# A four-layer graph network on one core: the first layer's means transposed as tile pairs, the order of two layers, and passes joined with their index tables loaded a layer ahead

## The edit

1. **Sage0's means in pairs.** DVE writes the means densely, so that 128 columns hold two tiles. `turn(c)` makes two transposes, into one half of `ps[4]` for even c, the other for odd c. Tile 0 of a pair comes out in the upper partitions, tile 1 in the lower; ACT evacuates each in a piece of 64x256. The own features go to the other half for each, by two DMAs with runs of 128 numbers. `hidden(c)` becomes two products of 256 columns with a column stride, one with `w0s` (the two halves of the weights swapped, loaded in setup), one with `w0`.
2. **Order.** In Sage0 PE makes turn(0) of the next block before products(m, 3), and ACT evacuates it before neighbours(3). In Sage1 ACT narrows before it copies the neighbours' parts.
3. **Passes joined.** `both_ways` has the fast way first and the general one in the Else. SP loads both chunks of `ix_now` in setup and, for each later pass, in the last block of the pass before (`lists_ahead`; Gin also loads `ix_dst`); POOL no longer waits for the first two. The last block's store and the waits for the stores stand behind the branch (`sync_end`). The roots pass is gone: its chain runs on DVE in Sage1 (`degrees`) in two parts, with the root on ACT. Degrees and Messages set back no semaphores on the fast way; the sets are 64 and 77.

```diff
@@ both_ways
-        with eng.If(way > 0):
+        with eng.If(way < 1):
+            windows()
+        with eng.Else():
             general()
-        with eng.Else():
-            windows()
@@ gather_pool
-            if v % 4 == 0:
-                pool.wait_ge(S("ix"), landed("ix", c))
+            if v % 4 == 0 and (not isinstance(c, int) or c >= 2):
+                pool.wait_ge(S("ix"), landed("ix", c - 2))
@@ class Pass
+        def lists_ahead(self, sp):
+            for u in range(2):
+                sp.wait_ge(S(f"rows{u}"), landed(f"rows{u}", (EB + 1 - u) // 2 - 1, ET))
+            for buf, ix in self.next_lists:
+                sp.dma_start(buf[:, :], ix[:, 0:2 * IX]).then_inc(S("next_lists"), 16)
...
             def body(m, i, u, v):
+                if windows and self.next_lists and isinstance(m, int) and m == NB - 1:
+                    self.lists_ahead(sp)
...
+                if exists(m + 1):
+                    self.store(sp, m, u)
...
+        def sync_end(self, sp):
+            self.store(sp, NB - 1, (NB - 1) % 2)
             for u in range(2):
                 sp.wait_ge(S(f"put{u}"), before(16 * len(self.stores) * (NB // 2)))
@@ Sage0
+        def half(self, u, tiles, k, own):
+            part = slice(0, D) if k == (1 if own else 0) else slice(D, P)
+            return load_a[u][part, tiles[0] * P:(tiles[-1] + 1) * P].rearrange("f (r k n) -> f r k n", k=2, n=P)[:, :, k, :]
...
+            if exists(m + 1):
+                self.evacuate(act, m + 1, 1 - u, 0)
             neighbours(3)
+
+        def evacuate(self, act, m, u, c):
+            act.wait_ge(S(f"tr{c}"), now(m))
+            at = (c % 2) * 2 * P
+            for k in range(2):
+                last = nc.scalar.activation(self.half(u, range(c * CT, c * CT + CT), k, own=False),
+                                            ps[4][k * D:(k + 1) * D, at:at + 2 * P].rearrange("f (r n) -> f r n", n=P), ACT.Copy)
+            last.then_inc(S(f"ev{c}"), 1)
...
-                tile_transposes(pe, load_b[c // 2][:, (c % 2) * 512:(c % 2 + 1) * 512], ps[4]).then_inc(S(f"tr{c}"), 1)
+                for r in range(CT // 2):
+                    last = pe.transpose(ps[4][:, ((c % 2) * 2 + r) * P:((c % 2) * 2 + r + 1) * P],
+                                        load_b[c // 2][:, ((c % 2) * 2 + r) * P:((c % 2) * 2 + r + 1) * P], ident[:, :])
+                last.then_inc(S(f"tr{c}"), 1)
...
-                pe.matmul(ps[5], w0[:, :], load_a[u][:, c * 512:(c + 1) * 512], start=True, stop=True).then_inc(S(f"hid{c}"), 1)
+                for k, w in enumerate((w0s, w0)):
+                    pair = lambda t: t.rearrange("f (r k n) -> f r k n", k=2, n=P)[:, :, k, :]
+                    last = pe.matmul(pair(ps[5]), w[:, :], pair(load_a[u][:, c * 512:(c + 1) * 512]), start=True, stop=True)
+                last.then_inc(S(f"hid{c}"), 1)
...
             turn(0)
+            if ended is not None:
+                self.products(pe, ended, 3)
@@ Sage1
+        def degrees(self, ve):
+            V = nc.vector
+            T, L = z.tiles, z.tiles // 2
+            above, root = load_b[0][:, 0:T], load_b[1][:, 0:T]
+            parts = [(slice(0, L), sq[0][:, 0:L]), (slice(L, T), sq[1][:, 0:L])]
+            V.tensor_scalar(above, deg[:, :], 1.0, None, ALU.add).then_inc(S("above"), 1)
+            ve.wait_ge(S("root"), now(0))
+            for at, quot in parts:
+                V.reciprocal(quot, root[:, at]).then_inc(S("inverse"), 1)
...
+        def vector_loop(self, ve, windows):
+            for m in range(self.ahead - 1):
+                self.hots(ve, m, m, windows)
+            self.degrees(ve)
+            self.take_block(ve, 0, 0, 0, windows)
...
-            neighbours(0)
-            neighbours(1)
-            if windows and exists(m + 1):
-                self.narrow(act, *later(m, i, u), 0)
...
+            for q in range(2):
+                hidden(2 * q)
+                hidden(2 * q + 1)
+                if windows and exists(m + 1):
+                    self.narrow(act, *later(m, i, u), q)
+                neighbours(2 * q)
+                neighbours(2 * q + 1)
@@ Messages, Degrees
-                    start_at_one(sp, other)
...
+                        start_at_one(sp, mine)
```

More of the change, by code:

```diff
@@ L112, in next_pass, with same_set @@
         return sets[1 - current[0]]
+    def same_set():
+        current[0], first[0] = 1, 1
+        names.clear()
+        return sets[1]
     def start_at_one(sp, semaphores):
@@ L940, in sync_loop, with store @@
                 body(m, m // 2, m % 2, m)
+            if windows and self.next_lists:
+                sp.wait_ge(S("next_lists"), before(16 * len(self.next_lists)))
+        def store(self, sp, m, u):
+            for table, buf, W, signals in self.stores:
+                for name in signals:
+                    sp.wait_ge(S(name), now(m))
+                sp.dma_start(block_of(table, m, W), buf[u][:, 0:NT * W]).then_inc(S(f"put{u}"), 16)
+        def sync_end(self, sp):
+            self.store(sp, NB - 1, (NB - 1) % 2)
             for u in range(2):
@@ L1729, in evacuate @@
             def evacuate(c):
-                act.wait_ge(S(f"tr{c}"), now(m))
-                A.activation(load_a[u][D:P, c * 512:(c + 1) * 512], ps[4][D:P, :], ACT.Copy).then_inc(S(f"ev{c}"), 1)
+                self.evacuate(act, m, u, c)
             def hidden(c):
@@ L1764, in tensor, with front @@
         def tensor(self, pe, m, i, u, windows):
-            self.products(pe, m, 3)
-            self.front(pe, *later(m, i, u), windows)
-        def front(self, pe, m, i, u, windows):
+            if not exists(m + 1):
+                self.products(pe, m, 3)
+            self.front(pe, *later(m, i, u), windows, m)
+        def front(self, pe, m, i, u, windows, ended=None):
             if not exists(m):
@@ L2126, in block @@
                 u = v % 2
-                if v % 4 == 0:
-                    pool.wait_ge(S("ix"), landed("ix", c, 2))
+                if v % 4 == 0 and (not isinstance(c, int) or c >= 2):
+                    pool.wait_ge(S("ix"), landed("ix", c - 2, 2))
                 for h in range(2):
@@ L2427, in build @@
         setup()
-        Degrees(1, None, General(sums_t, D)).emit()
-        Sage0(2, a["x_rows"], General(sums_t, D, table=a["x_rows"])).emit()
-        roots(3)
-        Sage1(4, n1_t, General(sums2_t, H, table=n1_t)).emit()
-        Sage2(5, n2_t, General(sums_t, D, table=n2_t)).emit()
-        Gcn1(6, y1_t, General(sums_t, D, table=y1_t)).emit()
-        Gcn2(7, y2_t, General(sums_t, D, table=y2_t)).emit()
-        Gin(8, x2_t, General(sums_t, D, table=x2_t)).emit()
-        Messages(9, x3_t, None).emit()
-        Update(10, None, General(sums_t, D, direct=msg_t)).emit()
+        Degrees(2, None, General(sums_t, D)).emit()
+        Sage0(1, a["x_rows"], General(sums_t, D, table=a["x_rows"])).emit()
+        Sage1(2, n1_t, General(sums2_t, H, table=n1_t)).emit()
+        Sage2(3, n2_t, General(sums_t, D, table=n2_t)).emit()
+        Gcn1(4, y1_t, General(sums_t, D, table=y1_t)).emit()
+        Gcn2(5, y2_t, General(sums_t, D, table=y2_t)).emit()
+        Gin(6, x2_t, General(sums_t, D, table=x2_t)).emit()
+        Messages(3, x3_t, None).emit()
+        Update(7, None, General(sums_t, D, direct=msg_t)).emit()
 OUT_ROWS = (100000, D)
```

101 lines of the change are left out of this document (44 added, 57 removed).

## The computation

```python
def _sage_layer(h, src, dst, deg, w_self, w_neigh, b):
    summed = segment_sum(h[src], dst, N)
    return relu(h @ w_self + (summed / deg[:, None]) @ w_neigh + b)   # deg = max(count, 1)

x = layernorm(x + sage(sage(sage(x, 64->128), 128->128), 128->64))
x = layernorm(x + gcn(relu(gcn(x))))    # xw = x @ W; sum over edges and the node itself of
                                        # xw[s] * dis[s] * dis[d], dis = 1/sqrt(count + 1)
x = layernorm(x + gin(x))               # h = x + sum; x + relu(relu(h @ W1 + b1) @ W2 + b2)
m = mlp([x[src], x[dst], edge])         # 160 -> 128 -> 64, one for each edge
x = layernorm(x + mlp([x, segment_sum(m, dst)]))   # 128 -> 128 -> 64
```

## Where the time went without the edit

| | |
|---|---|
| median of 3 runs | 5244.6 us (5239.62 to 5244.79) |
| the profiled execution | 5236.44 us, span 5234.7 us |
| mean granted clock of PE | 0.936 |
| busy: PE, DVE, ACT, POOL | 4230.7, 3327.6, 2740.8, 3297.9 us |

### Profiler output for the unedited kernel

One profiled execution on the slowest core, in us unless ns is written; L12 is line 12 of the kernel. 1 busy time (PEld: TensorE's weight loads), 2 busy tenths in 40 slices (PEclk: granted clock), 3 DMA queues, 4 the chain that ended last, 5 costly groups with the idle time before them and its releaser, 6 DMA issues. The chain is left out here.

```text
span 5234.7 us, 115742 instructions
## 1 busy us (share of the span) xinstructions
PE 4230.7 (81%) x31393; PEld 3749.4 (72%) x31394; DVE 3327.6 (64%) x6779; ACT 2740.8 (52%) x6900; POOL 3297.9 (63%) x3162
## 2 busy tenths in 40 slices
PE   2899999689999799887999555447888499999997
PEld 1788888588888699887999455445666377666765
DVE  5454454477777488785676577666888355565555
ACT  0455555444444488774444376665666244444444
POOL 1544444187777377756777577747777477777772
PEclk9999999899999899998999777768999799999999
DMA  1677777456666488776787566656777244444442
GB/s 30 204 227 232 235 226 233 156 201 225 221 218 218 172 265 266 250 235 224 271 277 268 156 190 186 192 160 185 220 224 222 74 114 122 114 123 116 115 115 90
DMA packets 442518, 990.98 MB, mean 189 GB/s; under 512 B 157141, under 2 KB 195957, under 8 KB 419960
## 3 DMA queue, kind: packets, MB, share of 16 engines
q1 hardware_dynamic: 341560, 872.37, 49.0%
q0 software_dynamic: 100800, 116.72, 10.8%
HBM read 452.11 MB, written 380.15 MB: 159 GB/s over the span
## 5 line engine op out<-in xcount | busy, mean ns | idle before, releaser
L735 PE MATMUL ps_all<-arena 128*128 x16000 | 2016.7, 285 | 554.0 <-DMA arena<-arena 384.3
L735 PEld LDWEIGHTS ps_all<-arena 128*128 128x128 f32 x16000 | 1983.2, 203 | 624.0 <-issue 623.8
L664 POOL DMA_INDIRECT arena<-n_t,ix_now x784 | 914.8, 1167 | 485.5 <-issue 226.6
L664 POOL DMA_INDIRECT arena<-y_t,ix_now x784 | 804.0, 1025 | 355.7 <-issue 241.0
L664 POOL DMA_INDIRECT arena<-x_rows,ix_now x392 | 375.1, 957 | 441.3 <-PE ps_all L735 303.7
L1097 ACT ACTIVATE arena<-bytes 128x2048 f32<-128x2048 uint8 (+1 forms) x300 | 476.1, 1619 | 307.7 <-DMA bytes<-pairs_d 209.8
L1606 PEld LDWEIGHTS ps_all<-w,tp 128*128 128x128 f32 x4000 | 478.5, 192 | 159.8 <-issue 118.8
L1606 PE MATMUL ps_all<-w,tp 128*128 128x128 f32 x4000 | 496.5, 277 | 71.0 <-ACT store_b L1740 38.9
L664 POOL DMA_INDIRECT arena<-x_t,ix_now x392 | 391.6, 999 | 182.2 <-issue 119.0
L694 DVE TENSOR_TENSOR arena<-iota,window 128x1024 f32<-128x1024 f32 x302 | 363.5, 1220 | 98.2 <-ACT bytes L1062 91.9
L1855 DVE SCALAR_TENSOR_TENSOR tmp<-ps_all,invdeg,load_a 128x128 f32<-128x128 f32 x800 | 225.2, 344 | 211.1 <-PE ps_all L735 188.6
(11 more groups left out here) (202 smaller groups left out, 7861.9 us busy)
## 6 DMA issues: line engine op xcount, KB each, us to landing
x_t<-store_a SPq DMA_DIRECT2D x150, 512.0 KB, 3.2
s_t<-store_a SPq DMA_DIRECT2D x50, 1024.0 KB, 3.9
n_t<-store_b SPq DMA_DIRECT2D x50, 1024.0 KB, 6.2
load_a<-s_t SPq DMA_DIRECT2D x50, 1024.0 KB
bytes<-pairs_d SPq DMA_DIRECT2D x100, 512.0 KB, 6.8
y_t<-store_b SPq DMA_DIRECT2D x100, 512.0 KB
load_b<-x_t SPq DMA_DIRECT2D x100, 512.0 KB
arena<-arena SPq DMA_DIRECT2D x147, 192.0 KB
```

The lines of the kernel that those rows point to most:

```text
L664: pool.indirect_dma_start(out=slot_rows(at, W, pitch), out_offset=None, in_=table, in_offset=bass.IndirectOffsetOnAxis(ap=ix_now[:, at:at ...
L735: last = pe.matmul(out(j, 2) if wide else out(j, 1), hot, both(rows) if wide else rows, start=(k == 0), stop=(k == n - 1))
```

## Expected

PE was taken to bound Sage0, PE with POOL close behind Sage1, and waits the starts of passes. Savings 66 + 44 + 53 = 163 us off 5236.4 gave 5073.4, 5081.6 on the median's footing, forecast 5082, range 5050 to 5134.

## Timing with the edit

Change in run time: -2.6%.

The changed kernel takes 5105.8 us (median of 4 runs, 5105.15 to 5110.18) against 5243.4 of the kernel before on the same chips (4 runs): a ratio of 0.974, 95% interval 0.9724 to 0.9757. It is 2.6% faster. The forecast was 5082 in a range of 5050 to 5134; 138 us came where 163 were forecast.

The account below looks back on a forecast made before the run.

Parts of the forecast that it names:

- the three parts: Savings forecast for Sage0's blocks, Sage1's blocks and between passes: 66, 44 and 53 us.
- rival 2: Between passes: the taken branch costs at the end what it did at the start, 23 off the 53; 5105, chance 0.14.
- rival 1: Sage1 or Sage0 gives half: Sage1 waits for POOL, period 13.4, saves 31; Sage0 saves 50; 5111, chance 0.16.
- Sage0, 66 forecast: Sage0's blocks: period from 17.08 to 15.73 us by fewer transposes and shorter stalls; 67 over 50 blocks, taken as 66.
- the stall before turn(1): Sage0: PE's 0.28 us wait for ps[4] to be evacuated, claimed gone in each block.
- the Sage0 half of rival 1: In Sage0 hidden(1) waits for relu(0), so Sage0 saves 50 us; within a rival of chance 0.16.
- rival 3: More comes: Sage0's 0.73 stall goes too, or POOL's ramps shorten, 15 to 20 us more; 5063, chance 0.12.
- Rival 4: Sage0: strided 256-column passes cost as much as 512-column ones or more; 5254 (no change) to 5334, chance 0.07.
- Sage1, 44 forecast: Sage1's blocks: period from 14.04 to 13.15 us as PE's stalls of 0.66 and 0.46 shrink; 0.89 x 49 = 44.
- those 4.29: Sage1: the 4.29 us neighbours waits for DVE on ACT; narrowing put first fits inside, relu 1.7 us sooner.
- Between passes, 53 forecast: Starts of passes: gross 57.5 us from roots, earlier tables, issue, Degrees and Messages, less 4.5 for later stores and kept bytes.
- the sign of rival 2: Between passes: the last store of a pass issued 3 us or more after the last result.

Follow-up runs that it names:

- e4: Changed kernel, but in Sage1 SP stores a block's kept bytes a block earlier, ahead of the outputs of the block before; 5077.3 us, 0.9695 of the kernel before.
- e3: Changed kernel with ACT's order in Sage1 undone, the narrowing behind neighbours again; 5137.7 us in one run.
- e7: On e4: next layer's tables loaded one block earlier, their landing waited for behind the last store; 5071.6 us in one run.
- e5: Changed kernel with the branch as before (general way first, fast way in the Else), tables still loaded a layer ahead; 5102.9 us in one run.
- e11: Changed kernel with both undone: branch as before and index tables loaded at the start of each pass; 5121.2 us in one run.
- e6: Changed kernel, branch still turned, but index tables loaded at the start of each pass with POOL waiting for them; 5101.0 us in one run.
- e8: On e4: in Gin, SP loads a block's kept bytes before the skewed copies of the same round; 5043.3 us in one run.
- e12: On e4 with the edits of e7 and e8: in Sage0 the sums of chunk 0 also stand before products(3); 5119.3 us.
- e9: The kernel before, unchanged, run again for a second trace; 5231.1 us in one run.

## Looking back

### Why the prediction was right, and where it was not

The time is in the range and the three parts came in their order of size, 24 us short of the forecast. It is luck that 5105.8 is also the 5105 of rival 2 and close to the 5111 of rival 1: the shortfall came from a wait that none of them named (3), from Gcn1's end and setup (4) and from passes that were not touched (6).

1. **Sage0, 66 forecast, 63.7 measured.** The terms hold: a turn is 0.22, a pair of half-width passes 0.43 to 0.51 (0.43 to 0.44 taken), the stall before turn(1) is gone, that before products(3) shrank by 0.22. The period is 15.82 where 15.73 was forecast; the difference is spread over hidden, which takes 0.86 to 0.94 where 0.86 to 0.90 was forecast, and one turn of 0.27 (524.45 to 524.72). That hidden(1) waits for relu(0), the Sage0 half of rival 1, is not in the rows, and neither is rival 3: the stall before products(3) is still 0.56.
2. **Rival 4, half-width passes as dear as whole ones: wrong**, by the same rows: two of them take 0.43 to 0.51, not 0.86.
3. **Sage1, 44 forecast, 34.1 measured.** The step that failed is "the narrowing reads one-hot matrices that DVE made a block earlier: put first, it runs inside those 4.29". That is true of its input. It was not asked what frees its output: the bytes' buffer is free when the store of two blocks ago has landed, and SP issues that store behind the outputs of its block. Behind neighbours this wait was covered, in front of it not. e4 takes it away and brings 28 more, to 12.94 us a block, below the forecast's 13.15 and at its 12.92 for a PE without stalls; e3 shows that the order gave the 34, and its waits view has no wait for this store. The forecast also took one block, 14.04, for the mean, which is 14.26: the order saved 0.81 of the 0.89 a block, from a higher start. The period after, 13.45, is rival 1's 13.4, but its mechanism, POOL, is not what e4 found.
4. **Between passes, 53 forecast, about 48 measured** (50.5 at the starts, less 0.8 at the ends, less the 1.4 that Sage1's end owes to its order by e3: 48.3). Roots, the cleared semaphores and the first gather 1.3 to 1.5 us after the barrier (five starts) came as said. Missing are setup, 3.1 later where 0.8 was priced (the last copy of its tables ends at 107.5 instead of 104.5; what the rest is was not tried), and Gcn1's end, 3.0 longer. At Gcn1's end the last store waits behind the landing of the tables:

```profile
...
2781.26 1.25 SPq L883 DMA_DIRECT2D ix_now<-src_ix  x1
...
2784.28 1.28 DVE L1424 TENSOR_TENSOR store_a<-store_a,sq 128x512 f32<-128x512 f32 x2
2787.02 0.35 SPq L966 DMA_DIRECT2D y_t<-store_b  x1
2787.47 0.37 SPq L966 DMA_DIRECT2D own_t<-store_a  x1
```

   own_t is ready at 2785.6 (2784.28 and 1.28) and goes out at 2787.47, 1.9 later; the sign of rival 2 was 3 or more. y_t, ready 2.4 earlier (2783.2), goes out at 2787.02; in the kernel before it went out at once. e7 gives 2.2 of it back.
5. **Rival 2, the jump costs at the end what it cost at the start.** Half true, for another reason than argued. With the tables there, turning the branch is worth 3.7 us in all (e5), as 6.9 at the starts is set against 3.2 at the ends. It pays because it takes SP's issue out of POOL's way, and once the tables are there it is hardly in the way: e11 against e6 is 13.2, e5 against the changed kernel 3.7. The forecast priced the steps one behind the other and its sum was 5 off, but neither edit has a price of its own.
6. **Gin and Gcn2, nothing forecast, +16.4 in the profile.** Their code is the same. In Gin ACT waits for kept bytes whose landing varies, first before and then after:

```profile
...
3852.49 1.06 ACT L1097 ACTIVATE arena<-bytes 128x1024 f32<-128x1024 uint8 x1 [1.74 <-DMA bytes<-hot_d]
...
3862.48 1.06 ACT L1097 ACTIVATE arena<-bytes 128x1024 f32<-128x1024 uint8 x1 [0.90 <-DMA bytes<-hot_d]
```

```profile
...
3711.22 1.06 ACT L1128 ACTIVATE arena<-bytes 128x1024 f32<-128x1024 uint8 x1 [3.78 <-DMA bytes<-hot_d]
```

   Before, most of these waits are between 0.9 and 1.8; in the profile after, long ones of 2 to 3.8 and short ones under 1 take turns. Their sum hardly differs, but DVE's wait for the squares behind them does. This is before, over 370 us; after has 51.5 and 33.9 (shown under e8):

```profile
...
ACT arena L1097 <- DMA bytes<-hot_d: 47.6, 33, 3.1
...
DVE stat L815 <- ACT sq L796: 22.0, 25, 2.3
```

   DVE's 12 us more are as much as Gin's blocks grew (12.4). This fits but does not prove it: over the whole pass this wait is 34 us before and 47 after, but 34 in e5 too, whose blocks of Gin take 535.8. e8 shows that taking ACT's wait away is worth some 20 us. It does not show that it is the cause of the 12: in e12, which has e8's edit and no such wait either, Gin's blocks are at 527.7. The granted clock does not look like the cause: it is a little lower in Gin after (0.95 against 0.98), but the blocks with a clock below 0.95 are the shorter ones (10.5 us against 11.0 at full clock). Gin's blocks are 525 and 528 in two traces before and 529 to 538 in nine after, 530 in the two of these where the tables are loaded at the start (e6, e11); e9 did not decide. Whether joined passes make Gin slower, and why Gcn2 took 4.0 more, stays open.

Of the sum, 163 less 10 (Sage1), 2 (Sage0), 5 (between passes) and 16 (Gin and Gcn2) is 130; the two spans differ by 130.3.

### What to carry to other kernels

When an instruction is moved ahead on its engine, ask three questions: what makes its input, what frees its output, and when the transfer that frees it was issued. A DMA that its issuing engine puts behind later work (here SP, the store of the kept bytes behind the outputs) can be late by a whole round, and shows only once its cover is gone. Two edits at one place (a branch and a load behind it) are priced together, since one can hide what the other costs. And work moved into a stall, as in e12, brings its own inputs forward by as much.

### What was not expected of the hardware

The blocks of a pass whose code is the same take 543 to 555 us (Sage2) or 529 to 538 (Gin) from one program to another, while the four whole runs of the changed kernel lie within 0.1%. At Sage2's start POOL starts its gather 1.62 us after the barrier with the taken branch in its way (e5) and 1.52 without, while SP's first DMA comes after 3.68 and 0.79. Over the five starts from Sage1 to Gin, POOL's gather comes after 1.60 to 1.92 with the taken branch and 1.29 to 1.54 without, SP's first DMA after 1.2 to 4.7 and 0.8: the same branch has a different price on each engine, and on SP from pass to pass. The Trainium skill, page "Runtime: NRT & Kernel Launch", section "Instruction fetch mechanics", lets a taken branch stall where its target is outside the pages held. SP's up to 3.9 us agree with it; no run here shows why POOL pays only 0.1 to 0.4. The mean granted clock over a pass's blocks is 0.98 to 1.00 in Sage0 but 0.70 to 0.74 in Gcn2, a mean between the clock's two levels, in all fourteen traces; PE is busy 78.6 us of 150 there (2950 to 3100 in the changed kernel) where it is 144.4 in Sage0. What sets the clock was not tried.
